# Differential attention on TensorE: 32-row products that alternate, and a mask split between spare pack rows and four small products

## The chip, the core and the metric

The kernel runs on one core of a Trainium2 chip. The metric is the device time of one execution in microseconds. Three runs of the kernel before gave 1449.81 us (median), 1447.89 us and 1450.09 us.

## What is computed

The program is a stack of layers on x of 16 batches, 256 tokens and 128 features: a routed mixture of experts, differential attention, the mixture of experts again, a dense block, linear attention and the dense block again. The change lies in the differential attention alone. Cut to what matters:

```python
q = (x @ Wq.T + bq).reshape(B, S, H, 2 * hd)      # H = 16 heads, hd = 8, S = 256
q1, q2 = q[..., :hd], q[..., hd:]                 # the same for k1, k2; rotary on all four
s1 = jnp.einsum('bhqd,bhkd->bhqk', q1, k1) * scale
s2 = jnp.einsum('bhqd,bhkd->bhqk', q2, k2) * scale
s1, s2 = where(causal, neg, s1), where(causal, neg, s2)
attn = softmax(s1) - lam * softmax(s2)
out = einsum('bhqk,bhkd->bhqd', attn, v)          # then a root-mean-square norm and Wo
```

So a batch has 32 maps ("m" in the kernel): 16 heads by two branches, each with inner products over 8 features.

## The kernel before

**Packs.** For each batch, q and k of a map stand in a pack of 32 columns: 8 columns of the half-precision value, 8 of its rest, 8 more of the value, then one column (number 24) that holds minus the row's maximum in q_pack and 1 in k_pack. The other seven columns are zero. Four maps' packs are transposed together, so that qT, qmT (the packs with the maxima in) and kT have, in each 128-row chunk c, map 4c+r in rows 32r to 32r+31.

**Plain and transposed scores.** A batch's scores are formed twice. Plain scores (scores, into s_ps, queries on the partitions) serve only to find each query's maximum: VectorE reduces them (maxima, L1915) into column 24 of q_pack. Those packs are transposed again into qmT, and the transposed scores (scores_T, into st_ps, keys on the partitions) come out with the maximum already taken off; ScalarE takes the exponential into prob (L1766), GpSimd zeroes what lies above the diagonal (affine_select, L1701), and TensorE multiplies by v into ot_ps (values, L2231).

**All 128 rows.** Both kinds of scores contract over all 128 rows of a chunk. So that one map of the four is taken, the keys come from k_one: a copy of kT per r in which only rows 32r to 32r+31 are not zero. Eight DMAs a batch on SyncE's queue copy kT into it (L1645); ScalarE clears it twice in the first two turns (L1797). The causal mask of the plain scores is a product of its own at the head of each step: the identity ident_bf against mask, 256 columns wide in L2183 (where two maps have 256 keys each, and only the right halves are masked) or 512 in L2186 (four maps of 128 keys).

**Turns and steps.** A loop over turns (turns) runs four batches at different stages at once: A is projected and packed, B gets its plain scores, C its transposed scores, exponentials and products with v, D its end. There are 19 turns for 16 batches; in 15 of them B and C are both there. Each turn has 24 steps u, and every engine walks through the steps in a fixed order that is written out by hand. On TensorE a step is scores(B, u), scores_T(C, u), in every even step values(C or D), and then in certain steps other work: transposes of xn (u 1), of oT (u 5 and 17), the projections (u 7 and 10), transposes of the packs (u 15, 19 to 22), routing for the next layer and so on. s_ps and st_ps have two buffers each, so the plain scores of step u wait for the reduction of step u-2 (max_ready), and the transposed ones for the exponential of step u-2 (exp_ready).

The lines that matter ahead are these two, of the step on TensorE and of the set-up on VectorE:

```python
                    if B is not None:
                        scores(B, u, 1 - par)
...
                        scores_T(C, u, par)
                    if u % 2 == 0 and u >= LAG and C is not None:
                        values(C, (u - LAG) // 2, par)
...
            def prepare_branch():
                nc.vector.tensor_copy(ident_bf[:], ident[:])
                nc.vector.tensor_copy(mask[:], later.causal[:].unsqueeze(1).broadcast_to([P, 4, P]))
```

## Time and profile before

| what | value |
|---|---|
| median of three runs | 1449.81 us (1447.89 to 1450.09) |
| the profiled execution's own time | 1454.48 us |
| its span, first to last instruction | 1452.6 us |
| granted TensorE clock, mean over the span | 0.907 |
| TensorE matmul busy | 1143.5 us (79%), 11758 instructions |
| VectorE busy | 980.7 us (68%) |
| GpSimd busy | 860.5 us (59%) |
| ScalarE busy | 723.5 us (50%) |
| attention stage, first xn to last turns | about 293 to 912 us |
| L1915, reduction of plain scores | 384 of 692 ns |
| L2191 / L2208, plain / transposed scores | 1024 / 1024 instructions |
| L2183 and L2186, mask products | 384 in the program (some records are missing in the trace) |

A matmul's length in a row includes its passage through the array; what it keeps others from is read from the distance between starts. "x16" merges sixteen instructions in a row. Times are microseconds from the span's start. In the products with v each single-precision matmul is two instructions.

### The profile page before, as it was taken

The numbers are of one execution on the slowest core, as the hardware profiler recorded it, in microseconds if no ns is written. First come the engines' busy times: TensorE is split into PE (matmuls) and PEld (weight loads), VectorE is DVE, ScalarE is ACT, GpSimd is POOL, SyncE is SP. The second block draws the span as 40 slices with busy tenths as digits, with TensorE's granted clock in tenths as the row PEclk, the third lists the DMA queues.
The fourth block names the chain that finished last, engine by engine and source line by source line (L and its number), as shares of the span: only waits on it lengthen the run. The fifth ranks groups of instructions, "written<-read, shape, count | busy, mean of one in ns | idle before, by whom it ended". The sixth has DMA issues, their size and how long they took to land. (4 is left out here: it accounts for less than half of the span.)

```text
span 1452.6 us, 32938 instructions
## 1 busy us (share of the span) xinstructions
PE 1143.5 (79%) x11758; PEld 858.1 (59%) x11805; DVE 980.7 (68%) x2602; ACT 723.5 (50%) x1311; POOL 860.5 (59%) x1033
## 2 busy tenths in 40 slices
PE   2546778448899999999999988578788397999878
PEld 1324666335666666666666665356666285777667
DVE  6556445367778788888788875376555583888773
ACT  4522333244666666666666675324344273444254
POOL 4754555423666667777777777624455330888852
PEclk9866999759999999999999998679899698999989
DMA  8113222100000001111111000322221300000001
GB/s 237 46 37 96 77 75 61 50 22 23 23 24 24 23 25 31 31 31 31 31 31 31 22 26 13 87 81 71 63 73 38 114 16 1 1 1 1 1 16 44
DMA packets 63884, 62.78 MB, mean 43 GB/s; under 512 B 10992, under 2 KB 53392, under 8 KB 63344
## 3 DMA queue, kind: packets, MB, share of 16 engines
q1 hardware_dynamic: 54288, 39.66, 10.5%
q0 software_dynamic: 9440, 21.02, 4.3%
q8 instruction: 99, 1.62, 0.5%
q14 instruction: 57, 0.47, 0.1%
HBM read 28.10 MB, written 24.17 MB: 36 GB/s over the span
## 5 line engine op out<-in xcount | busy, mean ns | idle before, releaser
L1915 DVE TENSOR_REDUCE diff_q_pack<-diff_s_ps 128x2 f16<-128x512 f32 (+1 forms) x384 | 261.8, 692 | 102.1 <-PE diff_s_ps L2191 99.5
L1766 ACT ACTIVATE diff_prob<-diff_st_ps 128x512 f32<-128x512 f32 x384 | 227.8, 601 | 181.3 <-PE diff_st_ps L2208 171.6
L1701 POOL TENSOR_SCALAR_AFFINE_SELECT diff_prob<-diff_prob 128x256 f32<-128x256 f32 (+1 forms) x384 | 186.2, 492 | 143.0 <-ACT diff_prob L1766 140.0
L423 POOL DMA_INDIRECT exp_ys<-moe_y_sb,moe_dest x156 | 157.4, 1009 | 176.3 <-ACT moe_y_sb L506 139.3
L2191 PE MATMUL diff_s_ps<-diff_k_one,diff_qT 128*128 128x128 f16 (+1 forms) x1024 | 149.8, 249 | 4.3 <-DVE diff_q_pack L1915 2.5
L2208 PE MATMUL diff_st_ps<-diff_qmT,diff_k_one 128*128 128x256 f16 (+1 forms) x1024 | 147.6, 247 | 0.3 <-ACT diff_prob L1766 0.2
L2231 PE MATMUL diff_ot_ps<-diff_prob,diff_v 128*32 128x128 f32 x3072 | 125.8, 282 | 16.7 <-DVE diff_oT L2109 10.2
L493 ACT ACTIVATE moe_act<-moe_g_ps 128x512 f32<-128x512 f32 x94 | 55.3, 588 | 117.6 <-remote 78.4
L499 ACT ACTIVATE moe_h_hi<-moe_h 128x512 f16<-128x512 f32 x94 | 59.2, 630 | 98.2 <-DVE moe_h L729 78.9
L1668 POOL TENSOR_TENSOR diff_rms<-diff_ms,all_neghalf 128x8 f32<-128x8 f32 x64 | 105.0, 1642 | 3.9 <-DVE diff_ms L1939 2.6
L2231 PEld LDWEIGHTS diff_ot_ps<-diff_prob,diff_v 128*32 128x32 f32 x3072 | 73.6, 110 | 52.2 <-POOL diff_prob L1701 25.5
L2191 PEld LDWEIGHTS diff_s_ps<-diff_k_one,diff_qT 128*128 128x128 f16 x1024 | 90.9, 99 | 20.2 <-issue 1.1
L710 DVE COPY moe_xgT<-moe_t_ps 128x512 f16<-128x512 f16 x78 | 32.8, 421 | 94.2 <-PE moe_t_ps L919 61.9
L729 DVE TENSOR_TENSOR moe_h<-moe_act,moe_u_ps 128x512 f32<-128x512 f32 x94 | 64.1, 682 | 36.9 <-ACT moe_act L493 14.1
L2532 POOL TENSOR_TENSOR lin_y<-lin_state,lin_qT 128x512 f32<-128x512 f32 x64 | 81.9, 1280 | 11.8 <-DVE lin_state L2675 9.6
L406 POOL DMA_INDIRECT exp_xs<-moe_xh,exp_rows x64 | 66.6, 1041 | 36.8 <-DVE exp_rows L604 18.7
L2208 PEld LDWEIGHTS diff_st_ps<-diff_qmT,diff_k_one 128*128 128x128 f16 x1024 | 82.9, 98 | 8.8 <-ACT diff_prob L1766 2.0
L2675 DVE TENSOR_TENSOR_SCAN lin_state<-lin_lam_ps,lin_kv 128x512 f32<-128x512 f32 x64 | 77.5, 1218 | 9.9 <-POOL lin_kv L2519 7.9
L937 PE MATMUL moe_g_ps<-moe_xgT,exp_up_hi 128*128 128x256 f16 x312 | 63.1, 298 | 24.4 <-DVE moe_xgT L710 23.9
L2746 PEld LDWEIGHTS lin_o_ps<-last_lin_wo,lin_y 128*128 128x128 f32 x512 | 64.9, 191 | 21.8 <-POOL lin_y L2532 18.5
L2183 PE MATMUL diff_s_ps<-diff_mask,diff_ident_bf 128*128 128x256 bf16 x256 | 72.0, 281 | 6.5 <-DVE diff_q_pack L1915 4.3
L2746 PE MATMUL lin_o_ps<-last_lin_wo,lin_y 128*128 128x128 f32 x512 | 70.2, 280 | 8.7 <-POOL lin_y L2532 8.1
(390 smaller groups left out, 3163.3 us busy)
## 6 DMA issues: line engine op xcount, KB each, us to landing
moe_xg<-exp_xs SPq DMA_DIRECT2D x78, 130.0 KB
diff_k_one<-diff_kT SPq DMA_DIRECT2D x128, 64.0 KB, 2.0
diff_yg<-exp_ys SPq DMA_DIRECT2D x14, 256.0 KB
ffn_yg<-exp_ys SPq DMA_DIRECT2D x6, 512.0 KB, 6.3
exp_ys<-moe_y_sb,moe_dest POOLq DMA_INDIRECT x156
all_x<-in_x SPq DMA_DIRECT2D x4, 512.0 KB, 5.0
moe_up<-in_w SPq DMA_DIRECT2D x16, 128.0 KB, 3.9
out<-all_x SPq DMA_DIRECT2D x8, 256.0 KB, 2.3
```

The source lines that it names most:

```text
L423: nc.gpsimd.indirect_dma_start(out=ew.ys, out_offset=bass.IndirectOffsetOnAxis(ap=dest[:, s, j:j + 1], axis=0), in_=y_sb[:, s % YR, j], in ...
L1668: nc.gpsimd.tensor_tensor(rms[:, j, heads], ms[:, j, heads], neghalf[:, 0:8], ALU.pow).then_inc(rms_ready, 1)
L1701: nc.gpsimd.affine_select(out=pr, in_=pr, compare_op=ALU.is_ge, fill=0.0, base=0, pattern=[[0, n], [1, P]], channel_multiplier=-1).then_in ...
L1766: nc.scalar.activation(prob[:, u % RING], st_ps[:, u % 2], ACT.Exp, scale=SCALE).then_inc(exp_ready, 1)
L1915: nc.vector.tensor_reduce(q_pack[:, par, j, m0:m0 + n, 3 * HD], s_ps[:, u % 2].rearrange("p (m k) -> p m k", m=n), op=ALU.max, axis=AX.X, ...
L2183: nc.tensor.matmul(out.rearrange("p (m k) -> p m k", k=P)[:, 1::2], ident_bf[:], mask[:, 0:2], start=True, stop=False, skip_group_check=True)
L2191: last = nc.tensor.matmul(out[:, i * wd:(i + 1) * wd], qT[:, par, c, j * P:(j + 1) * P], k_one[:, par, r, c, 0:wd], start=False, stop=True ...
L2208: last = nc.tensor.matmul(st_ps[:, u % 2, i * wd:(i + 1) * wd], k_one[:, par, r, c, key * P:(key + 1) * P], qmT[:, par, c, q0:q0 + wd], st ...
L2231: last = nc.tensor.matmul(ot_ps[32 * r:32 * r + 32, c // 2, col:col + P], v[:, par, key, (m0 + i) // 2], src, start=bool(key) and c % 2 == ...
L2532: nc.gpsimd.tensor_tensor(y[:, f % RING], state[:, f % STATES], qT[:, b], ALU.mult).then_inc(y_ready, 1)
L2675: nc.vector.tensor_tensor_scan(state[:, f % STATES], lam_ps[:, b], kv[:, f % RING], 0.0, ALU.mult, ALU.add).then_inc(state_ready, 1)
L2746: last = nc.tensor.matmul(o_ps[:, b, t * P:(t + 1) * P], y[:, f % RING, t * P:(t + 1) * P], wo[:, f], start=(f == 0 and t == 0), stop=(f = ...
```

## The change

1. Plain and transposed scores contract over 32 rows only: operand slices qT[rows], kT[rows], qmT[rows] of the one map, instead of 128 rows with zeros. k_one, its eight DMAs a batch, its clears and its semaphores go; kT gets two buffers.
2. The two kinds are written interleaved (products): one plain product, one or two transposed ones, and so on. The plain products of a step lie in the 32 rows r = (u+2) mod 4 and the transposed ones in r = u mod 4, never the same. To have the maps of one step in one r, both kinds now take maps m0, m0+4, ... (unit, score_unit), and the weights' columns are reordered on the host (by_branch), so that the two branches of a head are four maps apart.
3. The mask of whole 32-by-32 blocks above the diagonal comes from six of the packs' spare columns (three for each half of the queries): FAR = 60000 in k_pack against -60000 in q_pack. Only the four triangles on the diagonal are left; they are added by four small products (triangles) of 32 rows, 64 or 128 columns each, at the end of the step.
4. In step 0 plain and transposed products stay apart (the transposes of q_pack stand between them).
5. The products with v are written so that four in a row still go to four different groups of 32 output partitions.

```diff
-            def scores(B, u, par):
...
-                    nc.tensor.matmul(out.rearrange("p (m k) -> p m k", k=P)[:, 1::2], ident_bf[:], mask[:, 0:2], start=True, stop=False,
-                                     skip_group_check=True)
...
-                    last = nc.tensor.matmul(out[:, i * wd:(i + 1) * wd], qT[:, par, c, j * P:(j + 1) * P],
-                                            k_one[:, par, r, c, 0:wd], start=False, stop=True, skip_group_check=True)
-                last.then_inc(s_ready, 1)
+            def products(B, C, u, par):
...
+                def score(i):
+                    c, r = divmod(s0 + 4 * i, 4)
+                    rows = slice(32 * r, 32 * r + 32)
+                    return nc.tensor.matmul(s_ps[:, u % 2, i * sw:(i + 1) * sw], qT[rows, 1 - par, c, j * P:(j + 1) * P],
+                                            kT[rows, 1 - par, c, 0:sw], start=i == 0, stop=False, skip_group_check=True), rows
+
+                def score_T(i):
+                    c, r = divmod(t0 + 4 * i, 4)
+                    rows = slice(32 * r, 32 * r + 32)
...
+                    return nc.tensor.matmul(st_ps[:, u % 2, i * tw:(i + 1) * tw], kT[rows, par, c, key * P:(key + 1) * P],
+                                            qmT[rows, par, c, q0:q0 + tw], start=True, stop=True)
+
+                def triangles(rows):
+
+                    out = s_ps[:, u % 2].rearrange("p (m k) -> p m k", m=sn)
+                    for b in range(4):
+                        k0 = sw - P + 32 * b
+                        last = nc.tensor.matmul(out[:, :, k0:k0 + 32], own_block[rows, b], triangle[rows, 0:sn], start=False, stop=(b == 3),
+                                                skip_group_check=True)
+                    return last
+
+                for quarter in range(4):
+                    if B is not None and quarter * sn % 4 == 0:
+                        _, rows = score(quarter * sn // 4)
+                    if C is not None and quarter * tn % 4 == 0:
+                        last = score_T(quarter * tn // 4)
+                        if quarter * tn // 4 == tn - 1:
+                            last.then_inc(st_ready, 1)
+                if B is not None:
+                    triangles(rows).then_inc(s_ready, 1)
...
             def turn(A, B, C, D, par):
                 norms, routes, places, sends = groups(D)
                 for u in range(STEPS):
-                    if B is not None:
-                        scores(B, u, 1 - par)
+                    if u == 0:
+                        products(B, None, u, par)
...
-                        scores_T(C, u, par)
+                    products(B if u else None, C, u, par)
```

```diff
+        def score_unit(u):
+
+            r = (u + 2) % 4
+            if u < 16:
+                return 1, u // 4 * 8 + r, 2
+            return 0, (u - 16) // 4 * 16 + r, 4
...
-                for half in range(2):
-                    wait_apart(sp, packT_ready, A * 4 + (4 if half else 1), made)
...
-                        sp.dma_start(k_one[rows, par, r, ch], kT[rows, ch]).then_inc(k_one_ready[half], 16)
...
             def prepare_packs():
-                nc.vector.memset(q_pack[:].bitcast(F32), 0.0).then_inc(packs_ready, 1)
-                nc.vector.memset(k_pack[:].bitcast(F32), 0.0).then_inc(packs_ready, 1)
+                once(nc.vector.memset(q_pack[:].bitcast(F32), 0.0))
+                once(nc.vector.memset(k_pack[:].bitcast(F32), 0.0))
+                for b in range(4):
+                    rows = slice(32 * b, 32 * b + 32)
+                    for j in range(2):
+                        at = 3 * HD + 1 + 3 * j
+                        if b:
+                            last_k = nc.vector.memset(k_pack[rows, j, :, at:at + b], FAR)
+                        if b < 3:
+                            last_q = nc.vector.memset(q_pack[rows, :, j, :, at + b:at + 3], -FAR)
...
             def prepare_branch():
-                nc.vector.tensor_copy(ident_bf[:], ident[:])
-                nc.vector.tensor_copy(mask[:], later.causal[:].unsqueeze(1).broadcast_to([P, 4, P]))
+                once(nc.vector.memset(own_block[:], 0.0))
+                for r in range(4):
+                    rows = slice(32 * r, 32 * r + 32)
+                    for b in range(4):
+                        nc.vector.tensor_copy(own_block[rows, b, 32 * b:32 * b + 32], ident[rows, rows])
+                    nc.vector.tensor_copy(triangle[rows], later.causal[rows, rows].unsqueeze(1).broadcast_to([32, 4, 32]))
```

**Where the order of TensorE moves.** First, steps 4 and 5 of a turn with all four batches; each row is a matmul with its tiles and the size of its output, xN merges N like it. Before:

```order
L2183 MATMUL diff_s_ps<-diff_mask,diff_ident_bf 128x2x128
L2191 MATMUL diff_s_ps<-diff_k_one,diff_qT 128x256 x2
L2208 MATMUL diff_st_ps<-diff_qmT,diff_k_one 128x256 x2
L2231 MATMUL diff_ot_ps<-diff_prob,diff_v 32x128 x8
L2183 MATMUL diff_s_ps<-diff_mask,diff_ident_bf 128x2x128
L2191 MATMUL diff_s_ps<-diff_k_one,diff_qT 128x256 x2
L2208 MATMUL diff_st_ps<-diff_qmT,diff_k_one 128x256 x2
L2334 MATMUL diff_m_ps<-all_ident,diff_oT 128x128 x8
```

Now:

```order
L2193 MATMUL diff_s_ps<-diff_kT,diff_qT 128x256
L2200 MATMUL diff_st_ps<-diff_qmT,diff_kT 128x256
L2193 MATMUL diff_s_ps<-diff_kT,diff_qT 128x256
L2200 MATMUL diff_st_ps<-diff_qmT,diff_kT 128x256
L2208 MATMUL diff_s_ps<-diff_triangle,diff_own_block 128x2x32 x4
L2245 MATMUL diff_ot_ps<-diff_prob,diff_v 32x128 x8
L2193 MATMUL diff_s_ps<-diff_kT,diff_qT 128x256
L2200 MATMUL diff_st_ps<-diff_qmT,diff_kT 128x256
L2193 MATMUL diff_s_ps<-diff_kT,diff_qT 128x256
L2200 MATMUL diff_st_ps<-diff_qmT,diff_kT 128x256
L2208 MATMUL diff_s_ps<-diff_triangle,diff_own_block 128x2x32 x4
L2347 MATMUL diff_m_ps<-all_ident,diff_oT 128x128 x8
```

The mask product at the head of each step is gone, the plain (diff_s_ps) and transposed (diff_st_ps) products alternate, and four small products stand at the end, behind the last transposed one. The products with v (diff_ot_ps) and the transposes of oT stay where they were.

Second, steps 20 to 22, where packs are transposed (diff_m_ps from diff_q_pack). Before:

```order
L2231 MATMUL diff_ot_ps<-diff_prob,diff_v 32x128 x8
L2406 MATMUL diff_m_ps<-diff_ident_h,diff_q_pack 128x128 x8
L2186 MATMUL diff_s_ps<-diff_mask,diff_ident_bf 128x512
L2191 MATMUL diff_s_ps<-diff_k_one,diff_qT 128x128 x4
L2208 MATMUL diff_st_ps<-diff_qmT,diff_k_one 128x256 x2
L2416 MATMUL diff_m_ps<-diff_ident_h,diff_q_pack 128x128 x8
L2186 MATMUL diff_s_ps<-diff_mask,diff_ident_bf 128x512
L2191 MATMUL diff_s_ps<-diff_k_one,diff_qT 128x128 x4
L2208 MATMUL diff_st_ps<-diff_qmT,diff_k_one 128x256 x2
L2231 MATMUL diff_ot_ps<-diff_prob,diff_v 32x128 x8
```

Now:

```order
L2245 MATMUL diff_ot_ps<-diff_prob,diff_v 32x128 x8
L2419 MATMUL diff_m_ps<-diff_ident_h,diff_q_pack 128x128 x8
L2193 MATMUL diff_s_ps<-diff_kT,diff_qT 128x128
L2200 MATMUL diff_st_ps<-diff_qmT,diff_kT 128x256
L2193 MATMUL diff_s_ps<-diff_kT,diff_qT 128x128 x2
L2200 MATMUL diff_st_ps<-diff_qmT,diff_kT 128x256
L2193 MATMUL diff_s_ps<-diff_kT,diff_qT 128x128
L2208 MATMUL diff_s_ps<-diff_triangle,diff_own_block 128x4x32 x4
L2429 MATMUL diff_m_ps<-diff_ident_h,diff_q_pack 128x128 x8
L2193 MATMUL diff_s_ps<-diff_kT,diff_qT 128x128
L2200 MATMUL diff_st_ps<-diff_qmT,diff_kT 128x256
```

The 128-row transposes stood between 128-row products on one side or both; they now stand between products with v (32 output columns) and products of 32 rows, or between two groups of 32 rows. Counted over such a turn in the two orders, neighbours that use the array in a different shape (all of it, 64 rows, 32 rows, or 32 columns) number 35 before and 55 now.

## Rows read from the trace of the kernel before

**Rows 1.** Windows: busy us (count) of PE, PEld, DVE, ACT, POOL; clock, DMA, over ten turns.

```profile
452.40:818.40 366.00, 337.36 (x4434) 244.37 (x4461) 302.44 (x746) 244.30 (x430) 272.40 (x398) 1.00 0.11 29
```

**Rows 2.** TensorE in order of time, two steps; columns: start us, length us, what.

```profile
613.87 0.38 PE L2208 MATMUL diff_st_ps<-diff_qmT,diff_k_one 128*128 128x256 f16 x2
614.09 0.27 PE L2183 MATMUL diff_s_ps<-diff_mask,diff_ident_bf 128*128 128x256 bf16 x1
614.20 0.38 PE L2191 MATMUL diff_s_ps<-diff_k_one,diff_qT 128*128 128x256 f16 x2
614.42 0.39 PE L2208 MATMUL diff_st_ps<-diff_qmT,diff_k_one 128*128 128x128 f16 x4
614.74 0.64 PE L2231 MATMUL diff_ot_ps<-diff_prob,diff_v 128*32 128x128 f32 x16
615.31 0.28 PE L2183 MATMUL diff_s_ps<-diff_mask,diff_ident_bf 128*128 128x256 bf16 x1
...
622.19 0.39 PE L2186 MATMUL diff_s_ps<-diff_mask,diff_ident_bf 128*128 128x512 bf16 x1
622.42 0.39 PE L2191 MATMUL diff_s_ps<-diff_k_one,diff_qT 128*128 128x128 f16 x4
622.64 0.38 PE L2208 MATMUL diff_st_ps<-diff_qmT,diff_k_one 128*128 128x256 f16 x2
```

**Rows 3.** VectorE, groups of instructions of the same ten turns, costliest group.

```profile
L1915 DVE TENSOR_REDUCE diff_q_pack<-diff_s_ps 128x2 f16<-128x512 f32 (+1 forms) x241 | 164.8, 692 | 59.1 <-PE diff_s_ps L2191 57.2 <-issue 1.1
```

**Rows 4.** VectorE in order of time, first and last of 16 rows without a gap.

```profile
614.07 0.70 DVE L1915 TENSOR_REDUCE diff_q_pack<-diff_s_ps 128x2 f16<-128x512 f32 x1 [1.64 <-PE diff_s_ps L2191]
614.68 0.42 DVE L2113 TENSOR_TENSOR diff_osq<-diff_o,diff_rms 128x256 f32<-128x256 f32 x1
...
622.84 0.70 DVE L1915 TENSOR_REDUCE diff_q_pack<-diff_s_ps 128x4 f16<-128x512 f32 x1
623.52 0.74 DVE L1981 TENSOR_TENSOR exp_xh<-diff_n_xn,exp_xh 128x512 f16<-128x512 f32 x1
```

**Rows 5.** TensorE in order of time: products with v, cut after four; transposes of oT.

```profile
614.74 0.32 PE L2231 MATMUL diff_ot_ps<-diff_prob,diff_v 128*32 128x128 f32 x4
614.87 0.51 PE L2231 MATMUL diff_ot_ps<-diff_prob,diff_v 128*32 128x128 f32 x12
...
603.83 1.07 PE L2334 MATMUL diff_m_ps<-all_ident,diff_oT 128*128 128x128 f32 x8
604.73 0.27 PE L2183 MATMUL diff_s_ps<-diff_mask,diff_ident_bf 128*128 128x256 bf16 x1
```

**Rows 6.** TensorE in order of time, the products of ranks: 32, 24, 16, 8 columns.

```profile
600.43 0.24 PE L2266 MATMUL diff_m_ps<-diff_either,exp_ones 128*128 128x32 f16 x4
600.53 0.27 PE L2183 MATMUL diff_s_ps<-diff_mask,diff_ident_bf 128*128 128x256 bf16 x1
```

**Rows 7.** TensorE in order of time, full array to 64 rows and back.

```profile
612.32 0.28 PE L2354 MATMUL diff_m_ps<-diff_wqkv_hi,diff_xT_lo 128*128 128x256 f32 x1
612.53 0.44 PE L2352 MATMUL diff_m_ps<-diff_bias_rows,diff_two_ones 64*128 64x384 f32 x1
612.90 0.45 PE L2354 MATMUL diff_m_ps<-diff_wqkv_hi,diff_xT_hi 128*128 128x384 f32 x1
```

**Rows 8.** All engines in order of time, the first turn.

```profile
300.48 0.91 DVE L1880 MEMSET diff_k_pack<- 128x1024 f32 x1 [0.16 <-issue]
301.10 0.52 PE L2354 MATMUL diff_m_ps<-diff_wqkv_hi,diff_xT_lo 128*128 128x384 f32 x1
...
302.04 0.22 DVE L1883 CAST diff_ident_h<-all_ident 128x128 f16<-128x128 f32 x1
302.18 0.68 DVE L1952 TENSOR_TENSOR diff_by_cos<-diff_m_ps,later_rope_cos 128x512 f32<-128x512 f32 x1
...
315.86 1.02 ACT L1834 ACTIVATE diff_qT<-diff_m_ps 128x1024 f16<-128x1024 f16 x1 [0.28 <-PE diff_m_ps L2406]
...
318.81 0.27 PE L2183 MATMUL diff_s_ps<-diff_mask,diff_ident_bf 128*128 128x256 bf16 x1 [1.25 <-DMA diff_k_one<-diff_kT]
```

More of the change, by code:

```diff
@@ L1635, in turn @@
                     return
-                if below(A, 2) and A == 1:
-                    sp.wait_ge(packs_ready, 7)
-                for half in range(2):
-                    wait_apart(sp, packT_ready, A * 4 + (4 if half else 1), made)
-                    if C is not None:
-                        wait_apart(sp, st_ready, C * STEPS + HALF * (half + 1), made)
-                    for r in range(4):
-                        rows, ch = slice(32 * r, 32 * r + 32), slice(4 * half, 4 * half + 4)
-                        sp.dma_start(k_one[rows, par, r, ch], kT[rows, ch]).then_inc(k_one_ready[half], 16)
+                wait_apart(sp, packT_ready, A * 4 + 4, made)
                 if ew and A + 2 < NB:
@@ L1651, in _ @@
             turns(sp, turn)
-            for half in range(2):
-                sp.wait_ge(k_one_ready[half], NB * 64)
             if routed:
@@ L1825, in turn @@
                             a.wait_ge(packT_in_psum, A * 4 + 1)
-                            if not below(A, 1):
-                                for half in range(2):
-                                    a.wait_ge(k_one_ready[half], A * 64)
-                            nc.scalar.activation(kT[:, 0:4], m16[0].rearrange("p (c q) -> p c q", q=S),
+                            nc.scalar.activation(kT[:, par, 0:4], m16[0].rearrange("p (c q) -> p c q", q=S),
                                                  ACT.Copy).then_inc(packT_ready, 1)
@@ L2167, in _ @@
         def _(pe):
-            def scores(B, u, par):
-                if below(B, 1) and u == 0:
-                    pe.wait_ge(prepared, 3)
-                if not (below(B, 1) and u < 2):
-                    pe.wait_ge(max_ready, B * STEPS + u - 1)
-                if u == 0:
-                    pe.wait_ge(packT_ready, B * 4 + 3)
-                    pe.wait_ge(k_one_ready[0], B * 64 + 64)
-                if u == 8:
-                    pe.wait_ge(k_one_ready[1], B * 64 + 64)
-                out = s_ps[:, u % 2]
-                j, m0, n = (1, 2 * u, 2) if u < 16 else (0, 4 * (u - 16), 4)
-                if j:
-                    nc.tensor.matmul(out.rearrange("p (m k) -> p m k", k=P)[:, 1::2], ident_bf[:], mask[:, 0:2], start=True, stop=False,
-                                     skip_group_check=True)
-                else:
-                    nc.tensor.matmul(out, ident_bf[:], mask[:].rearrange("p a b -> p (a b)"), start=True, stop=False,
-                                     skip_group_check=True)
-                wd = 512 // n
-                for i in range(n):
-                    c, r = divmod(m0 + i, 4)
-                    last = nc.tensor.matmul(out[:, i * wd:(i + 1) * wd], qT[:, par, c, j * P:(j + 1) * P],
-                                            k_one[:, par, r, c, 0:wd], start=False, stop=True, skip_group_check=True)
-                last.then_inc(s_ready, 1)
@@ L2222, in values @@
                 key = unit(u)[0]
+                n = unit(u)[2]
                 for part in ((1,) if key else (1, 0)):
[L2224 to L2233 removed]
+                    for two in range(n // 2):
+                        for w in (u, u + 1):
+                            m0 = unit(w)[1]
+                            pr = prob[:, w % RING].rearrange("p (m q) -> p m q", m=n)
+                            for i in (2 * two, 2 * two + 1):
+                                m = m0 + 4 * i
+                                c, r = divmod(m % 16, 4)
+                                rows = slice(64 * (r % 2) + 32 * (c % 2), 64 * (r % 2) + 32 * (c % 2) + 32)
+                                col = r // 2 * S + part * P
+                                src = pr[:, i, 0:P] if key else pr[:, i, part * P:(part + 1) * P]
+                                last = nc.tensor.matmul(ot_ps[rows, c // 2, col:col + P], v[:, par, key, m // 8 * 4 + r], src,
+                                                        start=bool(key) and r < 2, stop=not key, skip_group_check=True)
                 last.then_inc(pv_done, 1)
```

81 lines of the change are left out of this document (39 added, 42 removed).

## The prediction

> **What bounds the kernel now.** I read the windows first. Over ten turns of the attention stage, 366 us, VectorE is busy 302.4 us, GpSimd 272.4, ScalarE 244.3, and TensorE 337.4, that is 92% [rows 1]. VectorE's reductions number 241, 24 a turn [rows 3], so this is ten turns of 36.6 us, in each of which TensorE is busy 33.7 us and VectorE 30.2. A busy TensorE need not be a full one, since a row's length holds the way through the array, so next comes its order in time. There the starts follow one another without a hole: the mask product starts at 614.09, the plain ones at 614.20, the transposed ones at 614.42, the products with v at 614.74 and the next step at 615.31 [rows 2]. A matrix of 256 columns takes 0.11 us, one of 128 takes 0.055, and nothing there waits for another engine. So TensorE's own list sets most of the turn. It doesn't set all of it. From 614.07 to 624.26 VectorE runs sixteen rows without a gap [rows 4], so for 10.2 us of a turn of 36.6 it is VectorE's list that counts. And elsewhere VectorE waits for the plain scores, 57.2 us in ten turns [rows 3], or 5.7 us a turn. That 5.7 us is the most that any relief of TensorE alone can bring in a turn.
>
> **The change, part by part.**
>
> *The mask.* A step's one mask product of 256 columns took 0.11 us (614.09 to 614.20), one of 512 took 0.23 (622.19 to 622.42) [rows 2]. Four small products of 64 columns are 256 columns again, four of 128 are 512. By columns that is a change of nothing. It costs something only if a weight load takes longer than the 0.027 us in which 64 columns pass. The shortest products in the trace, 8 to 32 columns with a full half-precision load each, follow one another every 0.025 us: four of them fill the time from 600.43 to 600.53 [rows 6]. A step of the new order has ten such loads at most, 0.25 us, and 0.33 us of columns. I put the mask at zero.
>
> *The overlap.* Plain and transposed products now use different rows of the array and write different banks. If two such products run at once, the transposed ones vanish behind the plain ones: both take 0.22 us a step, whether as two of 256 columns or four of 128 (613.87 to 614.09, 614.20 to 614.42, and 622.42 to 622.64) [rows 2]. No row shows two products in different rows of the array at once. The nearest shows it for different columns: of the products with v four start together at 614.74 and the next at 614.87, so four took 0.13 us, while full-width single-precision transposes take 0.11 us each (eight from 603.83 to 604.73) [rows 5]. So the array does run separate parts at once. The bounds are 0 and 0.22 us a step; I take 0.21, near the upper one by that row, for a start a little later. With step 0 left out, where the two kinds stand apart, that is 23 x 0.21 = 4.8 us a turn.
>
> The Trainium skill ("TensorE: Matmul & The Clock Gate", Part 3) has row tiles running at once too, but with a measured 3.07 times from four tiles, not four times. No run here shows that loss. As an estimate from that page, if a pair lost as much (each product 1.3 times as long), 0.07 us a step would be given back, 1.5 us a turn, and the forecast below would be some 15 us higher.
>
> *Changes of shape.* The array seems to run empty whenever the shape changes. From the full array to 64 rows: 256 columns start at 612.32 and the 64-row product only at 612.53, 0.21 us for 0.11 us of columns [rows 7]. From 32 columns to the full array: twelve products with v from 614.87 are three rounds of 0.11, so up to 615.20, and the next starts at 615.31 [rows 5]. So 0.10 us each. The new order has 55 such borders a turn where there were 35, since the transposes and projections used to stand beside full-array scores. Twenty more cost 2.0 us a turn. Where TensorE waits at such a border anyway, part of that is hidden, so the bounds are 1 and 2.0 us; I take 2.0.
>
> *Net on TensorE:* 4.8 - 2.0 = 2.8 us less a turn. ScalarE and GpSimd get their input earlier in each step (the transposed scores come beside the plain ones and not behind them), which costs nothing; they are at 24 and 27 us a turn. The plain scores of a step are ready as long after its start as before: 0.33 us of columns in both orders, or 0.44 for four maps.
>
> *What of it reaches the end.* VectorE's list stays 30.2 us a turn. In its stretch without a gap, 10.2 of 36.6 us or nearly a third, TensorE only gets done earlier and then waits for max_ready; two buffers let it run two steps ahead, no more. So I count two thirds: 1.9 us a turn. With B and C both there in 15 turns, 15 x 1.9 = 28.5 us. In the turn with plain scores alone and in the one with transposed ones alone nothing overlaps, and the new borders cost perhaps 1 us together.
>
> *k_one.* The first plain product waited 1.25 us for the DMA into k_one and started at 318.81, while qT was there at 316.88 [rows 8]: about 1.2 us gained, once. In full turns the copies land long before use, and their queue carries little else. Taking them away is worth nothing there. ScalarE's two clears lie where it waits.
>
> *Set-up on VectorE.* Twelve small memsets come before the first rotation. TensorE had its input ready at 301.62, but VectorE began only at 302.18, right behind its small copy of 302.04 [rows 8]. So each added instruction lies on the path. The nearest row is that copy, 0.14 us from its start to the next one's: at most 12 x 0.14 = 1.7 us, at least a third of it; I take 1.5. The twenty added instructions of prepare_branch, 2.8 us by the same row, fall where VectorE has no scores to reduce before 318.81. If that cover were gone they would cost 1 to 2 us, once. Together with k_one: +0.3 us.
>
> **The sum.** The profiled execution took 1454.48 us. 1454.48 - 28.5 + 1 + 0.3 = 1427.3 us. The median of the runs is 4.7 us below that execution, so I forecast 1422.6 us, said as 1422. About 0.2%, 2.9 us, is what a measurement of this kernel can tell from no change.
>
> **Rivals.**
>
> *No overlap; slower.* The two kinds are told apart in the order but run one after the other, so the change doesn't do what it says. For it: no row shows row groups sharing, and matmuls start in order. Against it: the four column groups [rows 5]. Then only the twenty borders are left, 2.0 us a turn, of which two thirds to all reach the end: 20 to 30 us in 15 turns, 1470 to 1480 us. It decides from the point at which the overlap saves less than 2.0/23 = 0.09 us a step. Chance 0.21.
>
> *VectorE takes it.* With TensorE at about 31 us of list and VectorE at 30, each waits for the other at alternating places, and only a third or less of the 2.8 us stays: 1436 to 1449 us. For it: the stretch without a gap [rows 4]. Against it: 5.7 us of waiting for TensorE a turn [rows 3]. Chance 0.12.
>
> *All of it arrives.* The 2.8 us comes in full because the relief falls where VectorE starves, and some borders hide in waits, up to 3.5 us: 42 to 52 us less, 1398 to 1408 us. Chance 0.09.
>
> *Loads of 32 rows are slow.* If a load into one row group went at the pace of the single-precision transposes, 0.11 us each [rows 5], the ten loads of a step would take 1.1 us instead of the step's 0.55: 0.55 x 24 x 15 = 198 us more, about 1650 us. Against it stands 0.025 us for a full half-precision load [rows 6]. Chance 0.04. The Trainium skill ("TensorE: Matmul & The Clock Gate", section on LDWEIGHTS) gives columns over 1.2 GHz, which as an estimate is 0.107 us for 128 columns whatever the rows; the trace does not agree, at 0.025 us [rows 6].
>
> **How the numbers follow.** My forecast, 1408 to 1436 us, has 0.54. Faster by over 0.2% is that, the full gain and over half of VectorE's case: 0.54 + 0.09 + 0.07 = 0.70. Within 0.2%: 0.05. Slower: 0.21 + 0.04 = 0.25. The range goes from 1398 us, the end of the full gain, to 1476 us, inside the case without overlap. It leaves out slow loads (0.04), the upper part of no overlap (0.09) and a little below.
>
> **What would show it.** In the new profile a transposed product should start within 0.03 us of a plain one, and a step of B and C should take about 0.33 us (0.44 with four maps) to the start of what follows, plus 0.1 at a change of shape. A turn should be near 34.7 us, TensorE's waits for L1915's successor longer, and VectorE's waits for plain scores well under 5.7 us a turn. I am wrong if starts in a step lie 0.11 us apart all through (no overlap), if the four small products take more than 0.15 us in a two-map step (loads), or if a border costs much more than 0.1 us.

## The result

Over ten runs the changed kernel took 1663.44 us (1653.85 to 1680.28), the kernel before 1451.06 us (1443.63 to 1455.48). The ratio is 1.146, with a 95% interval of 1.142 to 1.149: slower by 212 us, where 1422 us had been forecast and the range ended at 1476 us. No case of the forecast describes what happened; one of them, slow loads at about 1650 us, comes near it in number alone.

### The profile page after: what moved, and what is told of

Its sections match the earlier page's. It is cut to its first block and busy times, and to the rows that moved or that the text cites. A ratio compares the mean times of both kernels' runs of the same rounds, so it can differ in the third digit from the quotient of the medians.

```text
span 1664.8 us, 35472 instructions
## 1 busy us (share of the span) xinstructions
PE 1364.1 (82%) x12957; PEld 1012.1 (61%) x12957; DVE 983.3 (59%) x2633; ACT 720.4 (43%) x1309; POOL 863.2 (52%) x1033
## 5 line engine op out<-in xcount | busy, mean ns | idle before, releaser
L2245 PE MATMUL diff_ot_ps<-diff_prob,diff_v 128*32 128x128 f32 x3072 | 193.6, 397 | 19.5 <-DVE diff_oT L2108 11.4
L2193 PE MATMUL diff_s_ps<-diff_kT,diff_qT 32*128 32x128 f16 (+1 forms) x1024 | 205.6, 334 | 4.7 <-DVE diff_q_pack L1914 3.8
L2200 PE MATMUL diff_st_ps<-diff_qmT,diff_kT 32*128 32x256 f16 (+1 forms) x1024 | 205.6, 335 | 0.0
L2208 PE MATMUL diff_s_ps<-diff_triangle,diff_own_block 32*128 32x64 bf16 (+1 forms) x1536 | 171.6, 253 | 0.0
L2208 PEld LDWEIGHTS diff_s_ps<-diff_triangle,diff_own_block 32*128 32x128 bf16 x1536 | 146.2, 132 | 20.0
L2245 PEld LDWEIGHTS diff_ot_ps<-diff_prob,diff_v 128*32 128x32 f32 x3072 | 108.1, 150 | 51.2 <-issue 25.6
L2193 PEld LDWEIGHTS diff_s_ps<-diff_kT,diff_qT 32*128 32x128 f16 x1024 | 72.0, 111 | 95.2 <-DVE diff_q_pack L1914 47.5
L990 PE MATMUL moe_o_ps<-exp_down_hi,moe_h_hi 128*128 x312 | 66.0, 232 | 14.7 <-issue 8.4
```

The costliest lines, as they stand in the source:

```text
L2193: return nc.tensor.matmul(s_ps[:, u % 2, i * sw:(i + 1) * sw], qT[rows, 1 - par, c, j * P:(j + 1) * P], kT[rows, 1 - par, c, 0:sw], start= ...
L2200: return nc.tensor.matmul(st_ps[:, u % 2, i * tw:(i + 1) * tw], kT[rows, par, c, key * P:(key + 1) * P], qmT[rows, par, c, q0:q0 + tw], st ...
L2208: last = nc.tensor.matmul(out[:, :, k0:k0 + 32], own_block[rows, b], triangle[rows, 0:sn], start=False, stop=(b == 3), skip_group_check=True)
L2245: last = nc.tensor.matmul(ot_ps[rows, c // 2, col:col + P], v[:, par, key, m // 8 * 4 + r], src, start=bool(key) and r < 2, stop=not key, ...
```

## The profile after

The page of the changed kernel, parts 1 and 2: busy time, share of the span and instructions of each engine, and the granted TensorE clock over forty slices of the span.

```profile
PE 1364.1 (82%) x12957; PEld 1012.1 (61%) x12957; DVE 983.3 (59%) x2633; ACT 720.4 (43%) x1309; POOL 863.2 (52%) x1033
...
PEclk9768997555585555555555656656899869799989
```

The line of the clock is the answer. In the kernel before the clock stood at 1.0 without a break from 343 to 896 us, nearly the whole attention stage. Here the stage (291.7 to about 1060 us, the eighth to the twenty-sixth slice) stands at 5 or 6 but for one slice. The windows of the stage (columns as in [rows 1]): first ten whole turns, then a stretch of 13.6 us at the full clock that lies ahead of them, then one of 109.2 us at half the clock inside them:

```profile
496.00:1008.00 512.00, 486.89 (x5182) 349.01 (x5181) 302.71 (x745) 246.76 (x431) 274.00 (x398) 0.54 0.04 11
464.90:478.50 13.60, 11.07 (x171) 7.73 (x165) 10.88 (x24) 6.55 (x14) 9.16 (x12) 1.00 0.00 1
546.80:656.00 109.20, 105.02 (x1053) 75.24 (x1053) 61.38 (x152) 50.11 (x87) 55.54 (x84) 0.50 0.03 9
```

Ten turns take 512 us, where they took 366 [rows 1]. The clock's mean is 0.54: TensorE ran at 1.2 GHz for most of the time and at 2.4 GHz in short stretches. TensorE is busy 95% of it, VectorE has as much to do as before (302.7 us) and stands idle instead. VectorE's reduction of the plain scores, same ten turns:

```profile
L1914 DVE TENSOR_REDUCE diff_q_pack<-diff_s_ps 128x2 f16<-128x512 f32 (+1 forms) x240 | 164.5, 693 | 202.5 <-PE diff_s_ps L2208 201.6
```

VectorE waits 201.6 us for the last small product of a step, L2208, where it waited 57.2 us for the last plain one [rows 3]. Now a step on TensorE in order of time, at the full clock and then at half:

```profile
467.63 0.28 PE L2193 MATMUL diff_s_ps<-diff_kT,diff_qT 32*128 32x256 f16 x1
467.64 0.28 PE L2200 MATMUL diff_st_ps<-diff_qmT,diff_kT 32*128 32x256 f16 x1
467.75 0.27 PE L2193 MATMUL diff_s_ps<-diff_kT,diff_qT 32*128 32x256 f16 x1
467.76 0.27 PE L2200 MATMUL diff_st_ps<-diff_qmT,diff_kT 32*128 32x256 f16 x1
467.86 0.28 PE L2208 MATMUL diff_s_ps<-diff_triangle,diff_own_block 32*128 32x64 bf16 x4
468.07 0.64 PE L2245 MATMUL diff_ot_ps<-diff_prob,diff_v 128*32 128x128 f32 x16
468.64 0.28 PE L2193 MATMUL diff_s_ps<-diff_kT,diff_qT 32*128 32x256 f16 x1
...
653.47 0.39 PE L2193 MATMUL diff_s_ps<-diff_kT,diff_qT 32*128 32x256 f16 x1
653.47 0.39 PE L2200 MATMUL diff_st_ps<-diff_qmT,diff_kT 32*128 32x256 f16 x1
653.66 0.42 PE L2193 MATMUL diff_s_ps<-diff_kT,diff_qT 32*128 32x256 f16 x1
653.66 0.42 PE L2200 MATMUL diff_st_ps<-diff_qmT,diff_kT 32*128 32x256 f16 x1
653.87 0.42 PE L2208 MATMUL diff_s_ps<-diff_triangle,diff_own_block 32*128 32x64 bf16 x4
654.22 1.11 PE L2347 MATMUL diff_m_ps<-all_ident,diff_oT 128*128 128x128 f32 x4
```

At the full clock everything is as the prediction had it. A transposed product (L2200) starts 0.01 us behind each plain one (L2193). Two of 256 columns take 0.22 us, four small ones (L2208) begin at 467.86, and the products with v at 468.07, 0.44 us after the step's start: 0.33 us of columns and 0.1 us for the change of shape. Nothing of what the prediction named as a sign of being wrong (starts 0.11 us apart, small products over 0.15 us, a border much over 0.1 us) is there. At half the clock a like step takes 0.75 us, from 653.47 to 654.22, and TensorE's list becomes much longer than VectorE's.

The set-up in the first turn, against [rows 8]; VectorE's rows, and as the last one TensorE's first plain product:

```profile
296.51 0.91 DVE L1865 MEMSET diff_k_pack<- 128x1024 f32 x1 [0.28 <-DVE diff_q_pack L1864]
297.60 0.50 DVE L1873 MEMSET diff_q_pack<- 32x192 f16 x2 [0.17 <-DVE diff_k_pack L1865]
...
299.83 0.28 DVE L1871 MEMSET diff_k_pack<- 32x96 f16 x2
300.14 0.42 DVE L1877 TENSOR_TENSOR later_lam_in<-later_lam_in 128x256 f32<-128x256 f32 x1
...
301.06 0.68 DVE L1951 TENSOR_TENSOR diff_by_cos<-diff_m_ps,later_rope_cos 128x512 f32<-128x512 f32 x1
...
316.38 0.39 PE L2193 MATMUL diff_s_ps<-diff_kT,diff_qT 32*128 32x256 f16 x2
```

The small memsets take from 297.60 to 300.14, 2.5 us or 0.21 us each, not 0.14 us as the copy from which I had priced them. The first plain product comes at 316.38, no longer behind a DMA, 24.7 us after the first transpose of xn, where it was 23.0 us.

## Experiments

Two theories of the lower clock stood against each other. **Theory A**: products that fill only 32 of the array's 128 rows are what lowers the granted clock. **Theory B**: the array runs empty at 55 changes of shape a turn. The second round asks what the change is worth once the clock is left aside.

### e1: 64 rows instead of 32

```diff
-                    rows = slice(32 * r, 32 * r + 32)
+                    rows = slice(64 * (32 * r // 64), 64 * (32 * r // 64) + 64)
                     return nc.tensor.matmul(s_ps[:, u % 2, i * sw:(i + 1) * sw], qT[rows, 1 - par, c, j * P:(j + 1) * P],
-                                            kT[rows, 1 - par, c, 0:sw], start=i == 0, stop=False, skip_group_check=True), rows
+                                            k_one[rows, 1 - par, r, c, 0:sw], start=i == 0, stop=False, skip_group_check=True), rows
```

(The same in score_T; k_one, its DMAs and clears as in the kernel before.)

> The changed kernel with one thing altered in what TensorE does: plain, transposed and triangle products contract over 64 rows (two row groups) instead of 32; k_one with its zeros and DMAs is put back so that the scores are the same. The order, the columns, the overlap and the 55 changes of shape a turn stay as in the changed kernel. 
Measured: 1473.51 us, ratio 1.022 (1.011 to 1.034) to the kernel before. Windows of ten turns, and of one turn all at the full clock; then TensorE in order of time in that turn:

```profile
460.90:837.20 376.30, 317.72 (x5181) 236.07 (x5180) 301.70 (x745) 243.25 (x430) 274.55 (x398) 0.95 0.11 29
687.00:723.70 36.70, 30.09 (x513) 22.22 (x511) 29.96 (x77) 24.83 (x45) 29.01 (x42) 1.00 0.12 31
```

```profile
697.34 0.28 PE L2214 MATMUL diff_s_ps<-diff_k_one,diff_qT 64*128 64x256 f16 x1
697.35 0.28 PE L2221 MATMUL diff_st_ps<-diff_qmT,diff_k_one 64*128 64x256 f16 x1
697.46 0.27 PE L2214 MATMUL diff_s_ps<-diff_k_one,diff_qT 64*128 64x256 f16 x1
697.47 0.27 PE L2221 MATMUL diff_st_ps<-diff_qmT,diff_k_one 64*128 64x256 f16 x1
697.57 0.28 PE L2229 MATMUL diff_s_ps<-diff_triangle,diff_own_block 64*128 64x64 bf16 x4
697.78 0.65 PE L2266 MATMUL diff_ot_ps<-diff_prob,diff_v 128*32 128x128 f32 x16
...
700.29 0.35 PE L2386 MATMUL diff_m_ps<-diff_bias_rows,diff_two_ones 64*128 64x256 f32 x1 [0.57 <-ACT diff_v_new L1812]
...
705.42 0.41 PE L2395 MATMUL diff_m_ps<-all_ident,diff_osq 128*128 128x128 f32 x2 [1.39 <-DVE diff_by_sin L1973]
```

The overlap is that of the changed kernel, and so are 53 of its 55 changes of shape a turn (counted in the trace). The rows were doubled, and k_one with its DMAs is back. The clock went from 0.54 to 0.95, and where the changed kernel was 212 us slower than the kernel before, e1 is 32 us slower than the kernel before of its own session. Theory B falls: the changes of shape are nearly all there. The time still misses the 1420 to 1440 us that theory A gave for a clock of 1.0 throughout. One reason is that the clock still dips, mostly for 6.8 us in every second turn. But look at the turn with no dip as well: 36.7 us, where the prediction had 34.7. In the kernel before, the turn with the same work beside it takes 36.2 us:

```profile
671.80:708.00 36.20, 33.73 (x440) 24.14 (x441) 30.42 (x78) 24.87 (x45) 28.51 (x42) 1.00 0.13 31
```

The turns of the kernel before alternate between 36.0 and 37.2 us with the work beside them. The turns of e1 in which the clock dips are of the second kind and take 38.2 us. The last of the ten is of that kind too and has no dip (799.70 to 837.20): 37.5 us against 37.2. So in e1, at the full clock and with the overlap, nothing is gained: its turns are 0.3 to 0.5 us longer. TensorE is busy 30.1 us of the turn shown and not 33.7, and waits instead, among others 0.57 us for ScalarE's copy of v and 1.39 us for VectorE's rotation.

### e2: 128 rows

> The same, but all 128 rows, so no overlap and the 35 changes of shape of the kernel before; the alternating order, the four small products and the mask in the spare pack columns are kept. Theories A and B: clock 1.0 in the stage and a step as long as in the kernel before, 1440 to 1460 us. Rival C (the small products of 64 columns are what lowers the clock): clock about 0.54, over 1600 us.

Measured: 1470.69 us, ratio 1.020 (1.017 to 1.024). Ten turns:

```profile
454.40:836.30 381.90, 341.89 (x5187) 275.39 (x5184) 303.96 (x745) 244.82 (x430) 271.86 (x398) 1.00 0.11 28
```

The clock is 1.00, so neither the alternating order nor the small products lower it by themselves in the full array. Rival C is out in that form. But the time lies 11 us above what both theories gave at most: 38.2 us a turn with the columns and the 35 borders (changes of shape) of the kernel before. e5 looks into that.

### e3: both kinds in the same 32 rows

```diff
-            r = (u + 2) % 4
+            r = u % 4
```

> The changed kernel, but the plain products of a step are taken from the same 32 rows as the transposed ones, so that they can't overlap. Theory A: the clock stays at half; a turn gets 23 x 0.42 us = 9.7 us longer, 15 turns make 145 us: about 1800 us. Rival D (overlap is what lowers the clock, since two products at once leave the array idle more of the time): the clock goes back to 1.0 and a turn takes about 34.7 + 4.8 = 39.5 us, about 1490 to 1510 us.

Measured: 1833.87 us, ratio 1.272 (1.268 to 1.277). Ten turns:

```profile
532.80:1155.60 622.80, 610.42 (x5182) 437.72 (x5181) 305.82 (x745) 252.19 (x431) 274.52 (x397) 0.50 0.03 9
```

Without overlap the clock is at half all through, 0.50, and a turn takes 62.3 us, 11.1 more than in the changed kernel (9.7 expected). Rival D is out: overlap doesn't lower the clock. With the overlap it is a little higher, 0.54, which fits theory A, since two row groups work at once. The overlap and that bit of clock together are worth 11.1 us a turn here.

### e4: a filler of 128 rows and 512 columns in each step

```diff
+                if B is not None and (True):
+                    nc.tensor.matmul(s_ps[:, u % 2, 0:512], own_block[:, 0], own_block[:].rearrange("p a b -> p (a b)")[:, 0:512],
+                                     start=True, stop=True, skip_group_check=True)
```

> The changed kernel with a product of all 128 rows and 512 columns added ahead of the plain products of every step (its result is overwritten). It adds 0.21 us of columns and up to 1.5 changes of shape a step at full clock, some 8.7 us a turn. Theory A: the clock is near 1.0 in the stage, a turn takes about 34.5 + 8.7 = 43 us, in all about 1540 to 1580 us: faster than the changed kernel although it does more. Theory B: still more changes of shape, clock about 0.5, a turn about 52.7 + 17 = 70 us, over 1850 us.

Measured: 1532.63 us, ratio 1.063 (1.054 to 1.072). Ten turns:

```profile
504.40:899.80 395.40, 372.38 (x5423) 248.45 (x5421) 304.55 (x745) 246.57 (x430) 272.71 (x398) 1.00 0.05 14
```

More work and more changes of shape (71 a turn, where the changed kernel has 55), with the clock at 1.00: 91 us slower than the kernel before of its session, where the changed kernel was 212 us slower. The 32-row products are as they were. This is theory A's plainest case. It also rules out that the DMAs into k_one, back in e1 and e2, were what kept the clock up there, for e4 has none. The turn, 39.5 us, is shorter than the 43 us expected: like the border and the relief in e8 to e11 below, the filler reaches the end only in part.

### e5: 128 rows, plain products first

```diff
-                for quarter in range(4):
-                    if B is not None and quarter * sn % 4 == 0:
...
+                if B is not None:
+                    for i in range(sn):
+                        _, rows = score(i)
+                    triangles(rows).then_inc(s_ready, 1)
+                if C is not None:
+                    for i in range(tn):
+                        last = score_T(i)
+                    last.then_inc(st_ready, 1)
```

> The 128-row kernel (e2), but each step has its plain products and the four small ones first, and the transposed ones behind them, as in the kernel before. e2 was 2.0% slower than the kernel before, at a clock of 1.0 and with the same columns. Theory E (the plain scores, which VectorE waits for, come 0.22 us later in a step when the transposed products stand ahead of their last small product, and this delay goes straight into the turn): e5 is back at the kernel before, within 5 us. Rival F (four small products with a load each cost more than one wide one): e5 stays within 5 us of e2, some 28 us above the kernel before.

Measured: 1443.20 us, ratio 1.001 (0.999 to 1.004). Ten turns:

```profile
450.90:817.90 367.00, 342.14 (x5183) 258.90 (x5181) 301.60 (x745) 244.39 (x430) 272.51 (x398) 1.00 0.11 29
```

Theory E holds: e2's 2.0% were the plain scores that came 0.22 us later in each step. It cost 1.5 us a turn (38.2 against 36.7), some 30% of the 24 x 0.22 us and not all of it. And the new form of the mask, with its map order, is as free as the prediction had put it.

### e6: the filler in even steps, 256 columns

```diff
+                if B is not None and (u % 2 == 0):
+                    nc.tensor.matmul(s_ps[:, u % 2, 0:256], own_block[:, 0], own_block[:].rearrange("p a b -> p (a b)")[:, 0:256],
+                                     start=True, stop=True, skip_group_check=True)
```

> The changed kernel with a 128-row product of 256 columns ahead of the plain products in the even steps only: a quarter of the filler columns of e4. Theory A: it lifts the clock for at least a part of the stage. If the clock stays at 1.0, a turn takes some 37 to 38 us, 1450 to 1480 us in all; if it alternates, up to 1600 us. Theory B (changes of shape lower the clock), already unlikely: not faster than the changed kernel, 1663 us or more.

Measured: 1621.01 us, ratio 1.124 (1.117 to 1.131), with a wide spread, 1599.34 to 1692.6 us. Ten turns, and one among them at the full clock:

```profile
485.10:937.70 452.60, 426.13 (x5304) 304.21 (x5300) 306.30 (x745) 247.13 (x430) 273.09 (x398) 0.74 0.04 12
616.50:654.40 37.90, 33.11 (x544) 24.15 (x539) 30.37 (x73) 24.14 (x41) 27.67 (x41) 1.00 0.06 16
```

The clock alternates (0.74 in the mean), and the runs spread with it: the shortest had a mean clock of 0.787 over its whole span, the longest 0.710. The turn at the full clock is the nearest thing to the changed kernel without its clock problem: 37.9 us with twelve fillers and 63 changes of shape, against 37.2 us for the turn with the same work beside it in the kernel before.

### e7: without the small products

```diff
-                if B is not None:
-                    triangles(rows).then_inc(s_ready, 1)
```

(s_ready goes to the last plain product.)

> The changed kernel without its four small products a step; it leaves out the mask inside the 32-by-32 blocks on the diagonal, so the maxima take a few later keys in. Theory A: the clock stays at half, and the time falls by the columns left out at half clock: 16 x 0.21 + 8 x 0.43 = 6.8 us a turn, 16 turns, to about 1555 us. Rival C (the small products are what lowers the clock): clock 1.0, about 1420 to 1450 us.

Measured: 1496.34 us, ratio 1.038 (1.033 to 1.043). Ten turns:

```profile
460.60:855.30 394.70, 339.73 (x4223) 222.19 (x4220) 301.45 (x745) 242.65 (x430) 275.81 (x398) 0.77 0.05 14
```

This lies between the two expectations. The clock rises to 0.77, so the small products do have a part in lowering it, beside the time that they take. That fits theory A, since they fill 32 rows as well, with nothing in the other rows for most of their time. They are not its cause alone, since it stays under 1.0 without them, and e2 has them at 1.00 in 128 rows.

### e8 to e11: what relief of an engine is worth at the full clock

All four start from the kernel before. Three leave work out: e8 the mask in the maxima, e9 half of the keys in them, e11 three quarters of the transposed scores.

```diff
-                    nc.tensor.matmul(out.rearrange("p (m k) -> p m k", k=P)[:, 1::2], ident_bf[:], mask[:, 0:2], start=True, stop=False,
-                                     skip_group_check=True)
```

(e8; the 512-column one goes too.)

> The kernel before without the mask products of the plain scores (it leaves out the causal mask in the maxima; what lies above the diagonal is still zeroed later). TensorE's list gets 16 x 0.11 + 8 x 0.22 = 3.5 us shorter a turn, and the plain scores come 0.11 to 0.22 us earlier in each step; the clock should stay at 1.0. The prediction's reckoning (two thirds of what TensorE is relieved of reaches the end): 2.3 us a turn in 16 turns, about 37 us faster. Rival G (at full clock a turn is a chain through VectorE, ScalarE and TensorE, and relief of TensorE is mostly waited away): under 20 us faster.

```diff
-                nc.vector.tensor_reduce(q_pack[:, par, j, m0:m0 + n, 3 * HD], s_ps[:, u % 2].rearrange("p (m k) -> p m k", m=n),
+                nc.vector.tensor_reduce(q_pack[:, par, j, m0:m0 + n, 3 * HD], s_ps[:, u % 2].rearrange("p (m k) -> p m k", m=n)[:, :, 0:256 // n],
```

> The kernel before, but each of VectorE's 24 reductions a turn reads 256 of the 512 columns of a step (it leaves out half of the keys in the maxima); TensorE's list is unchanged. VectorE's list gets about 24 x 0.27 = 6.5 us shorter a turn. If TensorE's list alone set the turn, as the prediction had it for two thirds of a turn, at most a third of that arrives, 2 us a turn or about 33 us. Theory H (the turn is a chain that passes through both engines by turns): more than a third arrives, 3 us a turn or more, over 45 us faster. Rival I (TensorE is full throughout): under 15 us.

```diff
                 out = s_ps[:, u % 2]
+                if u % 2:
+                    nc.tensor.matmul(out[:, 0:8], ident_bf[0:64], mask[0:64, 0, 0:8], start=True, stop=True, skip_group_check=True)
```

> The kernel before, with a product of 64 rows and 8 columns (overwritten at once) at the head of each odd step: 24 more changes of shape a turn and next to no columns. At 0.10 us a change as read in the trace of before that is 2.4 us of TensorE a turn. If what TensorE loses reaches the end as fully as what it gained in e8 (25 us of 56 us, 45%), the kernel gets 1.1 us slower a turn, 15 to 20 us in all; if borders are paid in full, 38 us; if they hide in waits, under 5 us. The clock should stay at 1.0: if it falls, changes of shape do lower it, against theory A.

```diff
+                    w = wd if below(C, 1) and u < 2 else wd // 4
-                                            qmT[:, par, c, q0:q0 + wd], start=True, stop=True)
+                                            qmT[:, par, c, q0:q0 + w], start=True, stop=True)
```

> The kernel before, but the transposed products stream a quarter of their columns (three quarters of the transposed scores are left out; old values stand there). TensorE's list gets 8 x 0.16 + 16 x (2 x 0.08) or 4 x 0.03 ... in all about 3.5 us shorter a turn, the same relief as in e8 (25 us faster), but behind the plain products of a step, not ahead of them. The prediction counted relief as relief, wherever it lies: then about 25 us faster as well, or more. Theory J (what counts is how soon after a step's start the plain scores are ready for VectorE; the transposed products stand behind them and are hidden while VectorE works): under 12 us faster. The clock should stay at 1.0; if it falls, fewer columns in the full array already lower it.

Each product that e10 adds stands between two others, and most stand behind products with v, where there was a change of shape already:

```profile
642.61 0.64 PE L2233 MATMUL diff_ot_ps<-diff_prob,diff_v 128*32 128x128 f32 x16
643.19 0.18 PE L2181 MATMUL diff_s_ps<-diff_mask,diff_ident_bf 64*128 64x8 bf16 x1
643.30 0.28 PE L2185 MATMUL diff_s_ps<-diff_mask,diff_ident_bf 128*128 128x256 bf16 x1
```

So in eight of the twelve odd steps there is one more change of shape, and in four (steps 3, 11, 21 and 23, behind full-array products) there are two: 16 more a turn and not the 24 of the expectation, 51 in all. By the starts each product costs 0.11 us beyond the border ahead of it, so TensorE's list is 1.7 us longer a turn.

Ten turns each, in the order e8, e9, e10, e11:

```profile
439.10:791.10 352.00, 306.97 (x4223) 220.83 (x4221) 299.09 (x746) 242.29 (x430) 274.12 (x398) 1.00 0.12 30
```

```profile
446.20:796.30 350.10, 334.18 (x4433) 245.03 (x4461) 244.69 (x745) 244.03 (x430) 273.24 (x398) 1.00 0.12 31
```

```profile
456.50:832.80 376.30, 351.77 (x4554) 256.81 (x4582) 301.02 (x746) 244.12 (x430) 273.34 (x398) 1.00 0.11 29
```

```profile
450.90:809.70 358.80, 303.24 (x4434) 233.92 (x4460) 299.16 (x745) 242.43 (x430) 274.23 (x398) 1.00 0.11 30
```

| run | what it alters a turn | ratio (95%) | ten turns, us (before: 366.0) | us a turn |
|---|---|---|---|---|
| e8 | TensorE -3.5 us, ahead of the plain scores | 0.982 (0.979 to 0.985) | 352.0 | -1.4 |
| e9 | VectorE -5.8 us (302.44 to 244.69) | 0.983 (0.979 to 0.986) | 350.1 | -1.6 |
| e10 | 16 changes of shape more, TensorE +1.7 us, ahead of the plain scores | 1.013 (1.009 to 1.017) | 376.3 | +1.0 |
| e11 | TensorE -3.5 us, behind the plain scores | 0.993 (0.990 to 0.995) | 358.8 | -0.7 |

The clock is 1.00 in all four. e10 leaves it there with 51 changes of shape a turn and e4 with 71, where the changed kernel has 55 and 0.54. That settles theory B a second time. e10's time came out inside its expected 15 to 20 us, but by luck: fewer borders than counted, and more of each reaching the end, some 60% (1.0 of 1.7 us) where 45% was assumed. e8 lies between its two expectations (25 us faster). e9 is worth 25 us, 1.6 us a turn: less than theory H asked and more than rival I allowed, and inside what the prediction's reckoning gave at most (a third; it is 28% of 5.8 us). So both engines take part in the chain. e11 is the one that the prediction's reckoning fails on: the same relief as in e8, by the same engine, is worth half when it stands behind the plain scores, 0.75%, 11 us. Theory J holds.

## Why the prediction was wrong

**The step that failed** is the one that isn't there: what the change does to TensorE's clock, put at nothing without a reason. Every price in the sum (0.11 us for 256 columns, 0.33 us for a step, 0.10 us for a border) was read in windows at a granted clock of 1.00 [rows 1] and carried over, as if the clock were a property of the chip and not of what is sent through the array. No rival held that it might fall. The runs show that it does: clock 0.54 with 32 rows, 0.95 with 64, 1.00 with 128 (after, e1, e2), with the same order and columns. At a mean clock of 0.54 the ten turns took 512 us in place of 366. The first to the last transposes of xn lie 716.3 us apart instead of 522.6: 194 of the 212 us, and the rest is in the turns behind them, whose clock is low as well.

Point by point:

- *The overlap.* Right where it was measured in time: 0.01 us between the starts, 0.22 us for both kinds. The four products with v were the right row to price it by. "No overlap", my rival on the slow side, got the sign by another mechanism and with a price, 20 to 30 us, seven to ten times too small.
- *The mask.* Right: e5 is within 0.4% of the kernel before. That loads might be slow was rightly given little: a small product of 64 columns starts 0.027 us or a little more after the one before, at the full clock. That rival's 1650 us lies near the measured 1663 by chance; its mechanism isn't there. One of its readings was wrong: the 0.025 us that it set against the Trainium skill's 0.107 us is the pace at which loads follow one another, while a single load's row lasts 0.10 us (mean 99 ns for the loads of L2191), which is near that 0.107 us. It is the pace that the change depended on.
- *Changes of shape.* Right: 0.10 us each, and 20 more a turn. Some 60% of what e10 added reaches the end.
- *What of it reaches the end.* Wrong even at the full clock. I took two thirds of the net 2.8 us wherever it lay. e8 and e11 show 1.4/3.5 = 40% ahead of the plain scores and 0.7/3.5 = 20% behind them. The hidden products stand behind them: 4.8 x 0.2 = 1.0 us gained. Twenty borders at e10's price take 1.0 x 20/16 = 1.25 us back. That leaves a loss of 0.3 us, where I had 1.9 us a turn gained. In e1's undisturbed turns, of one kind and of the other, it is +0.3 and +0.5 us (37.5 against 37.2, 36.7 against 36.2). No run forces 32-row products to the full clock without a filler beside them. As an estimate, e4's fillers and borders put 6.6 us into TensorE's list ahead of the plain scores (24 x 0.21 and 16 x 0.10). At the 40% to 60% of e8 and e10 that is worth 2.6 to 4.0 us a turn, and e4's turn is 2.9 us longer than before (39.5 against 36.6). So at the full clock the changed kernel would stand between 1.1 us a turn under and 0.3 us over the kernel before, short of the 1.9 us in any case. Not shown by a run.
- *The stretch without a gap* [rows 4] was read rightly as VectorE's, but its idle 5.7 us elsewhere [rows 3] wasn't free to be had: e1's waits show that TensorE stands at the same places for the copy of v and the rotation.
- *Set-up and k_one.* Mis-sized: the memsets took 2.5 us and not 1.5, and the whole first turn up to the plain scores grew by 1.7 us (24.7 against 23.0), not 0.3. It doesn't matter in 212.
- The loss that the Trainium skill's 3.07 times from four row tiles ("TensorE: Matmul & The Clock Gate", Part 3) would mean for a pair didn't show: both pairs took 0.22 us. No run has four row tiles at once. Part 1 of the same page says that the clock is granted by how busy TensorE has been; the trace agrees that it isn't fixed, but TensorE was busy 95% of these turns by the profile, and at half the clock. That it also matters how many rows a product fills is what e1 and e2 show.

No run here is faster than the kernel before with all of its work done: e5 ties it, e8, e9 and e11 leave work out.

## What to carry to other kernels

Before dense full-array products are cut into products of 32 rows, ask what keeps the clock up. While it stands alone, a product of 32 rows takes as long as one of 128 rows that are mostly zeros (0.11 us for 256 columns in both kernels), and with the zeros the clock stayed at 1.00. Reread each price at half the clock and make that a rival. And ask of every microsecond that an engine is relieved of whether it lies ahead of or behind the result that the next engine waits for: here the one (e8) was worth twice the other (e11), and neither half of its length.

## What the runs showed of the hardware

- The granted clock in ten turns of one and the same stage, by rows per product: 0.50 (32, no overlap), 0.54 (32, two groups overlapping), 0.77 (the same without the small products), 0.95 (64, overlapping), 1.00 (128), 0.74 and 1.00 (32, with few and with many full-array columns between). TensorE's busy share doesn't tell them apart: 98% at 0.50, 95% at 0.54, 84% at 0.95, 90% at 1.00 (e3, after, e1, e2).
- More work can be faster: 24 products of 512 columns a turn, whose results are thrown away, brought the clock from 0.54 to 1.00, and the kernel from 212 us to 91 us above the kernel before of the same session.
- In e6 the clock alternates between its two levels, and the runs spread: 1599 to 1693 us in four, where the kernel before stays within 9 us in the same session.
- Two products in different row groups start 0.01 us apart and each keeps its full pace (two pairs of 256 columns in 0.22 us). A change of shape costs 0.10 us also from 32 rows to 32 columns (467.86 to 468.07 for 0.11 us of columns).
